# Layer one's normalisation moved from VectorE to ScalarE in the last phase of a two-layer graph network

## What was changed

ScalarE writes columns 1 to 255 of `nodes` with one activation per row tile, Identity with scale `rstd` and bias `shift`, in place of VectorE's subtract and multiply. GpSimd makes `shift` (minus mean times root) in `root`, and sets column 0 to 1.0. VectorE computes only the first feature of the core's own rows, and its scores wait for ScalarE. The lists of places are changed in part.

```diff
--- before.py
+++ after.py
@@ -223,16 +223,16 @@
 FREED = [None, None] + [POS["E", c - 2] for c in range(2, CHUNKS - 2)] + 2 * [POS["L", (CHUNKS - 1, 1)]]
 LEFT_ROW = POS["L", (2, 1)]
 
-RELU = [4, 6, 8, 11, 15, 19, 23, 26]
-ADD = [3, 7, 10, 10, 14, 18, 20, 25]
+RELU = [4, 6, 8, 11, 16, 19, 23, 26]
+ADD = [1, 11, 12, 12, 12, 19, 23, 26]
 STATS = [4, 6, 8, 11, 15, 19, 23, 26]
-NORM = [5, 8, 10, 13, 16, 20, 23, 27]
-HIGH = [6, 9, 14, 19, 21, 25, 25, 28]
-LOW = [7, 11, 15, 18, 23, 25, 27, 29]
-SCORES = [6, 8, 12, 14, 16, 21, 26, 27]
-BEND = [8, 10, 15, 19, 20, 24, 27, 29]
-EXPONENT = [9, 11, 15, 19, 23, 24, 27, 30]
-MASK = [9, 13, 15, 19, 23, 24, 28, 29]
+NORM = [5, 8, 10, 13, 16, 21, 25, 27]
+HIGH = [6, 8, 13, 18, 22, 25, 25, 29]
+LOW = [7, 11, 16, 18, 22, 25, 27, 29]
+SCORES = [5, 8, 13, 14, 16, 21, 26, 27]
+BEND = [7, 12, 14, 19, 20, 24, 27, 29]
+EXPONENT = [9, 13, 15, 19, 20, 24, 27, 29]
+MASK = [9, 13, 15, 20, 24, 24, 28, 29]
 OWN_DOTS = 17
 OWN_HALF = 27
 
@@ -334,6 +334,7 @@
         logit = sb("logit", [P, RT, 2])
         gate = sb("gate", [P, RT, 2])
         coef = sb("coef", [P, RT])
+        shift = sb("shift", [P, RT])
 
         bank_l = [psum("bank_l0"), psum("bank_l1")]
         bank_a = [psum("bank_a0"), psum("bank_a1")]
@@ -361,7 +362,7 @@
         hi_ready, lo_ready, unit_used = sem("hi_ready"), sem("lo_ready"), sem("unit_used")
         sums_ready = sem("sums_ready")
         kept = [sem("kept0"), sem("kept1")]
-        rep_ready, rows_ready = sem("rep_ready"), sem("rows_ready")
+        first_done, rep_ready, rows_ready = sem("first_done"), sem("rep_ready"), sem("rows_ready")
         turned, relu_done, added, stats_done = sem("turned"), sem("relu_done"), sem("added"), sem("stats_done")
         root_done, x1_ready = sem("root_done"), sem("x1_ready")
         x1hi_ready, x1sta_ready = sem("x1hi_ready"), sem("x1sta_ready")
@@ -773,15 +774,12 @@
             def normalise(to, r):
                 return dve.tensor_scalar(to, val[:, r, :], mv[:, r, 0:1], rstd[:, r:r + 1], ALU.subtract, ALU.mult)
 
-            def x1_rows(c):
-                dve.wait_ge(root_done, c + 1)
-                for r in range(RT):
-                    normalise(nodes[:, RT * c + r, :], r)
-                dve.drain()
-                if c == 0:
-                    dve.tensor_copy(own_first[:], nodes[:, 0:RT, 0:1])
-                    dve.drain()
-                dve.memset(nodes[:, RT * c:RT * c + RT, 0:1], 1.0).then_inc(x1_ready, 1)
+            def first_features():
+                dve.wait_ge(root_done, 1)
+                for r in range(RT):
+                    ins = dve.tensor_scalar(own_first[:, r, :], val[:, r, 0:1], mv[:, r, 0:1], rstd[:, r:r + 1], ALU.subtract, ALU.mult)
+                ins.then_inc(first_done, 1)
+                dve.wait_ge(x1_ready, 1)
 
             def dot(t, row, to):
 
@@ -796,6 +794,7 @@
                 ins.then_inc(left_ready, 1)
 
             def scores_right(c):
+                dve.wait_ge(x1_ready, c + 1)
                 for r in range(RT):
                     dot(RT * c + r, score_rows[:, 1, :], right[:, RT * c + r:RT * c + r + 1])
                 mine = slice(RT * c, RT * c + RT)
@@ -930,11 +929,9 @@
                 for c in range(CHUNKS):
                     if STATS[c] == q:
                         statistics(c + 1)
-                    if NORM[c] == q:
-                        x1_rows(c)
-                        dve.drain()
-                        if c == 0:
-                            scores_left()
+                    if c == 0 and NORM[c] == q:
+                        first_features()
+                        scores_left()
                     if LOW[c] == q:
                         x1_low(c)
                     if SCORES[c] == q:
@@ -1068,9 +1065,18 @@
                 act.wait_ge(turned, c + 1)
                 if c:
                     act.wait_ge(x1_ready, c)
+                if c == 1:
+                    act.wait_ge(first_done, 1)
                 for r in range(RT):
                     act.activation(val[:, r, :], bank_t[r // 2][:, (r % 2) * D:(r % 2 + 1) * D], ACT.Relu,
                                    scale=dinv[:, RT * c + r:RT * c + r + 1]).then_inc(relu_done, 1)
+
+            def x1_rows(c):
+
+                act.wait_ge(root_done, c + 1)
+                for r in range(RT):
+                    ins = act.activation(nodes[:, RT * c + r, 1:], val[:, r, 1:], ACT.Identity, scale=rstd[:, r:r + 1], bias=shift[:, r:r + 1])
+                ins.then_inc(x1_ready, 1)
 
             def x1_high(c):
                 act.wait_ge(x1_ready, c + 1)
@@ -1147,6 +1153,8 @@
                 for c in range(CHUNKS):
                     if RELU[c] == q:
                         relu(c)
+                    if NORM[c] == q:
+                        x1_rows(c)
                     if HIGH[c] == q:
                         x1_high(c)
                     if c == 0 and BEND[c] == q:
@@ -1229,8 +1237,15 @@
             def root(count, mine=slice(0, RT)):
                 pool.wait_ge(stats_done, count)
                 pool.tensor_scalar(var[:, mine], mv[:, mine, 1], EPS, None, ALU.add)
+                pool.tensor_scalar(shift[:, mine], mv[:, mine, 0], -1.0, None, ALU.mult)
                 pool.drain()
-                pool.tensor_tensor(rstd[:, mine], var[:, mine], half[:, mine], ALU.pow).then_inc(root_done, 1)
+                if count > CHUNKS:
+                    pool.tensor_tensor(rstd[:, mine], var[:, mine], half[:, mine], ALU.pow).then_inc(root_done, 1)
+                    return
+                pool.memset(nodes[:, RT * (count - 1):RT * count, 0:1], 1.0)
+                pool.tensor_tensor(rstd[:, mine], var[:, mine], half[:, mine], ALU.pow)
+                pool.drain()
+                pool.tensor_tensor(shift[:, mine], shift[:, mine], rstd[:, mine], ALU.mult).then_inc(root_done, 1)
 
             pool.wait_ge(eye_in, 16)
             diagonal(UNITS[START[0]])
```

## The program it belongs to

```python
def setup_inputs():      # what matters of it
    x = 0.5 + 0.2887 * normal((4096, 256))
    adj = (bernoulli(0.000976562, (4096, 4096)) or eye(4096)) * uniform((4096, 4096), 0.05, 1)
    # L0_gnn_weight, L1_gnn_W_sa, L1_gnn_W_gcnb: 256 x 256; a_sa: 1 x 512; Wa, Wb: 1 x 512; b_gcnb: 256

def layer0(x, adj, weight):
    dinv = (sum(adj, axis=1) + 1.0) ** (-0.5)
    aug = dinv[:, None] * (adj + eye(4096)) * dinv[None, :]
    return relu(aug @ x @ weight)

def layer1(x, adj_a, adj_b, W_sa, a_sa, W_gcnb, b_gcnb, Wa, ba, Wb, bb):   # both are adj
    attn_a = sigmoid(concatenate([adj_a @ x, x], axis=1) @ Wa.T + ba)
    attn_b = sigmoid(concatenate([adj_b @ x, x], axis=1) @ Wb.T + bb)
    h = x @ W_sa
    scores = (h @ a_sa[0, :256])[:, None] + (h @ a_sa[0, 256:])[None, :]
    e = where(adj_a != 0, exp(-leaky_relu(scores, 0.01)), 0.0)
    x_a = (e / (sum(e, axis=1, keepdims=True) + 1e-05)) @ h
    x_b = adj_b @ (x @ W_gcnb) + b_gcnb
    return sigmoid(attn_a * x_a + attn_b * x_b)

def reference(...):
    x = layernorm(x + layer0(x, adj, L0_gnn_weight))     # over the 256 features, eps 1e-05
    return layernorm(x + layer1(x, adj, adj, ...))
```

## Baseline

| what | value |
| --- | --- |
| median of 3 runs | 567.65 us (566.69 to 567.96) |
| profiled execution | 567.99 us |
| its span, slowest core | 566.2 us |
| spans of the 8 cores | 560.8 to 566.2 us |
| TensorE busy | 508.9 us (90%) |
| VectorE busy | 465.2 us (82%) |
| ScalarE busy | 320.3 us (57%) |
| GpSimd busy | 270.3 us (48%) |

### Its profile

How to read it: one execution, slowest core, us unless ns; L and a number is a source line. 1 busy time by engine, 2 the same in 40 slices (tenths; PEclk the granted TensorE clock), 3 DMA queues, 4 the chain that set the end, 5 groups by cost and what they waited for, 6 DMA issues and landing times.

```text
span 566.2 us, 6836 instructions; the slowest of 8 cores (560.8 to 566.2 us)
## 1 busy us (share of the span) xinstructions
PE 508.9 (90%) x2326; PEld 420.2 (74%) x2326; DVE 465.2 (82%) x646; ACT 320.3 (57%) x449; POOL 270.3 (48%) x205
## 2 busy tenths in 40 slices
PE   3079999799999999979999999999899999988894
PEld 3058777678888887858888888887688777866683
DVE  2798797698999999898688668489989999898835
ACT  2145875637692858645381575254868395856601
POOL 0182949598989989394071210045341634426001
PEclk9578999799999999979999999999999999999798
DMA  8999987997998799848658619984065383320000
GB/s 244 336 302 285 317 241 213 320 306 252 270 316 298 185 332 300 294 161 273 201 183 261 235 41 333 322 301 141 21 223 193 109 211 111 113 74 1 1 0 37
DMA packets 32674, 118.35 MB, mean 209 GB/s; under 512 B 4096, under 2 KB 5632, under 8 KB 29056
## 3 DMA queue, kind: packets, MB, share of 16 engines
q1 hardware_dynamic: 23424, 88.29, 46.9%
q10 hardware_dynamic: 9216, 29.63, 18.2%
HBM read 117.38 MB, written 0.52 MB: 208 GB/s over the span
## 4 chain that ended last, share of the span: by engine, by line
PE 49%; issue 15%; DVE 11%; POOL 8%; POOLq 6%; DMA 4%; ACT 3%; SPq 1%; DVEq 1%; ACTq 0%
PE bank_a L571 22%; PE bank_l L571 21%; POOL deg_left L1219 5%; DVE part_lo L713 4%; POOLq L1206 4%; PE bank_e L637 3%; DVE sta_lo L759 3%; DMA stay<-in_first 2%; DMA pieces<-in_rows 2%; DVE agg L727 2%; POOLq L1204 2%; SPq L478 1%; PE bank_e L571 1%; POOL deg_left L1202 1%; ACT pieces L1090 1%
## 5 line engine op out<-in xcount | busy, mean ns | idle before, releaser
L713 DVE TENSOR_TENSOR part_lo<-raw,part_hi 128x1024 fp32r<-128x1024 f32 (+1 forms) x109 | 172.2, 1585 | 20.3 <-ACT part_hi L1045 19.8
L1045 ACT ACTIVATE part_hi<-raw 128x1024 fp32r<-128x1024 f32 (+1 forms) x109 | 134.0, 1244 | 83.5 <-POOL raw L1189 20.1
L1202 POOL TENSOR_TENSOR deg_left<-deg_left,raw 128x512 f32<-128x512 f32 (+1 forms) x92 | 158.7, 1725 | 14.7 <-issue 6.0
L571 PE MATMUL bank_l<-part_hi,sta_hi 128*128 128x512 f32 x288 | 116.9, 406 | 13.1 <-DVE part_lo L713 9.3
L571 PE MATMUL bank_a<-part_hi,sta_hi 128*128 128x512 f32 x272 | 108.8, 400 | 11.6 <-DVE agg L727 6.3
L571 PE MATMUL bank_l<-part_hi,sta_lo 128*128 128x512 f32 x288 | 114.7, 399 | 0.0
L571 PE MATMUL bank_l<-part_lo,sta_hi 128*128 128x512 f32 x288 | 114.7, 399 | 0.0
L571 PE MATMUL bank_a<-part_hi,sta_lo 128*128 128x512 f32 x272 | 107.0, 393 | 0.0
L571 PE MATMUL bank_a<-part_lo,sta_hi 128*128 128x512 f32 x272 | 107.0, 393 | 0.0
L1219 POOL TENSOR_TENSOR deg_left<-deg_left,nodes 128x256 f32<-128x256 f32 x32 | 35.9, 1150 | 102.2 <-ACT deg_left L1072 102.2
L571 PEld LDWEIGHTS bank_l<-part_hi,sta_hi 128*128 128x128 f32 x288 | 55.7, 194 | 26.5 <-DVE part_lo L713 10.7
(11 more groups left out here) (128 smaller groups left out, 674.9 us busy)
## 6 DMA issues: line engine op xcount, KB each, us to landing
raw<-in_blocks SPq DMA_DIRECT2D x84, 512.0 KB, 6.9
pieces<-in_rows ACTq DMA_DIRECT2D x50, 512.0 KB, 7.1
raw<-in_blocks SPq DMA_DIRECT2D x16, 1024.0 KB, 7.6
raw<-in_own SPq DMA_DIRECT2D x8, 1024.0 KB, 4.9
nodes<-in_xt SPq DMA_DIRECT2D x6, 512.0 KB, 7.8
nodes<-in_first SPq DMA_DIRECT2D x6, 512.0 KB, 12.7
pieces<-in_first SPq DMA_DIRECT2D x4, 512.0 KB, 11.4
stay<-in_first SPq DMA_DIRECT2D x4, 512.0 KB, 14.5
```

Source lines behind the costliest of these rows:

```text
L571: ins = pe.matmul(banks[h][:], sta[:, s, h * P:(h + 1) * P], mov[:, cols], start=first and n == 0, stop=last and n == len(order) - 1)
L713: dve.tensor_tensor(made(part_lo, u), source(u), made(part_hi, u).bitcast(F32), ALU.subtract).then_inc(lo_ready, 1)
L1045: act.activation(made(part_hi, u), source(u), ACT.Copy).then_inc(hi_ready, 1)
L1202: ins = pool.tensor_tensor(to, p, q, ALU.add)
```

## Measured

The edit saved 0.94% of the run time.

The kernel after takes 562.38 us (560.5 to 562.82, 4 runs); beside it the kernel before took 567.17 us (565.78 to 567.96). The ratio is 0.9906, with a 95% interval from 0.989 to 0.9922: about 5.3 us faster. The forecast was 564.5 us. One of the five runs of the kernel with VectorE still loaded (587.37 us) was in a slower state, and its ratio is that of the other four, whose median is 571.63 us.

What follows compares the result with a forecast made beforehand. TensorE, fed through VectorE's low parts, was taken to bound the last phase, with at most 12 us to win. Terms 2.5 + 1 + 2 - 1 - 1 = 3.5 us less, rounded to 3: 564.5 us, range 559 to 569.

Steps and rivals of the forecast that it cites:

- Most of the freed VectorE time is slack: VectorE: about 16 us of normalisations, memsets and drains leave it, mostly slack, since it often waits for GpSimd's additions anyway.
- The seventh chunk gives 2.5 us, because wait and normalisation leave VectorE's path: Before the seventh chunk's low part: root wait 1.54 us and normalisation 1.39 us go; up to 2.5 us can be won.
- The strongest way to the other side: ScalarE stands at each normalisation, high parts come late, 1.2 us in three or four chunks: about 569 us; slower 0.24.
- The early chunk gives 1 us: The early chunk with the same order as the seventh should give about 1 us.
- Other places give 2 us: Elsewhere in the kernel, two more us expected, as VectorE's queue is shorter and relu starts sooner.
- The first chunk costs 1 us: First chunk: GpSimd's root, about 1.2 us longer, delays ScalarE and VectorE's scores; left scores came just in time; priced 1 us.
- The fifth chunk costs 1 us: Fifth chunk: layer two's low stationary stands behind the unit's own low part, 1.35 us, expected to show about 1 us.
- The last long wait stays as it is: TensorE's last long wait, 4.4 us, was expected to stay nearly as it is.

Runs made afterwards that it cites:

- the kernel with VectorE still loaded: The kernel after, with VectorE running four normalisation-shaped operations on its own scratch at each normalisation place, without waiting for the root: 572.15 us, ratio 1.0087.

## Looking back

### Why the prediction was right in the direction, and which steps failed

Forecast were 564.5 us and a gain of about 3 us; measured were 562.38 us against 567.17 us, 5.3 us by the ratio of 0.9906. The time lies in the range, but the sum came out so close by luck in part, because several terms missed in opposite directions.

**The main cause.** Two things together: VectorE no longer does the normalisation, and ScalarE does it far enough behind the relu not to stand for it. Moved to ScalarE at the old places, the kernel took 570.8 us (1.0059 of before). With the new places but VectorE normalising, it took 569.22 us (1.003): now ScalarE stands 6.92 us for VectorE's normalisation of the seventh chunk. With the move and only the sixth and seventh chunk's normalisation set later, from unit 20 to 21 and from 23 to 25, it took 563.82 us (0.9892); by the time between fixed events of the trace that is 2.9 of the 5.6 us gained, and the rest comes with the other lists of places. And with all of the change, but four operations per chunk of the same shape put back on VectorE, 15.0 us of work, it took 572.15 us (1.0087). What ends up shorter is TensorE's waiting for the low parts: between the transpositions of the first and the last finished chunk from 7.31 to 1.66 us in the mean of the cores.

**"Most of the freed VectorE time is slack."** This step failed. With 15.0 us of work put back on VectorE at the new places the kernel was about 10 us slower. Some of that is a wait at the first chunk which the kernel before did not have, so the 10 us say too much for what the freed time had cost there, but slack it is not.

**"The seventh chunk gives 2.5 us, because wait and normalisation leave VectorE's path."** The size was right, the wait of 2.52 us is gone, but the reason was half of it. The new places alone remove the wait too, with VectorE normalising, and pay for it later; and the move alone made it 4.40 us. The strongest way to the other side, as I had named it, that ScalarE stands still until the root comes back and holds up the high parts behind it, at 569 us, is what happens without the later place: 7.35 us of standing and 570.8 us. The sum had no term for the new lists.

**"The early chunk gives 1 us."** Right: its wait fell from 1.85 to 2.26 us, by core, to 1.10 to 1.15 us. The move does this alone: with the old places it was 1.04 to 1.08 us, and with the new places and VectorE normalising still 2.19 to 2.48 us.

**"Other places give 2 us."** They gave 1.3 us (sixth chunk, wait gone), 0.7 us (0.98 to 0.25 us), and about 2.7 us that were no wait at all: 137.88 minus 7.31 is 130.57 us of TensorE at work in that stretch, 129.53 minus 1.66 is 127.87 us. Most of that goes with the granted clock. On five of the eight cores of the kernel before, the clock that was not granted (one minus the granted clock, summed over the time) adds up to 3.4 us in this stretch, on the other three and on all cores of the kernel after to nothing; the mean is 2.1 us. A core of the kernel before (core 7), around the early chunk's wait, by the view of busy time in stretches (the last three columns are granted clock, DMA share and GB/s):

```profile
400.00:405.00 5.00, 2.74 (x13) 1.97 (x12) 4.93 (x11) 5.00 (x7) 1.52 (x3) 1.00 0.00 0
405.00:410.00 5.00, 5.00 (x16) 3.92 (x16) 5.00 (x5) 5.00 (x7) 0.00 (x0) 0.66 0.18 46
410.00:415.00 5.00, 5.00 (x28) 4.18 (x27) 4.17 (x6) 3.38 (x8) 1.33 (x2) 1.00 0.99 346
```

After a wait of 2.26 us the clock is 0.66 in the mean of 5 us, between the levels 1.00 and 0.50 (2.4 and 1.2 GHz), and 16 matmuls fall in them where 24 is usual. The second drop of these five cores follows the wait of 2.5 us at the seventh chunk. The length of the wait does not decide alone: another core (core 3) kept 1.00 after waits of 2.22 and 2.52 us. In the kernel after the waits of this stretch are at most 1.15 us, and the same core shows 1.00 there. The Trainium skill, page "TensorE: Matmul & The Clock Gate", section "Part 1: The HAM clock gate", names 1.2 GHz as the idle level of the clock; the level of 0.50 in these rows agrees with it.

**"The first chunk costs 1 us."** Less there, and more elsewhere: a new wait of 0.29 to 0.77 us on four of the eight cores, none on the others. It comes from the longer root: with the product of bias and root left out it was on none of the cores. That kernel took 559.87 us (0.9867), about 2 us less than the kernel after, so the product and its drain alone cost about 2 us, 0.8 us of it in the early chunk's wait, which fell from 1.13 to 0.29 us in the mean of the cores. The term was too small because the root became 1.9 us longer and not 1.2 us (at the fifth chunk from 1.41 to 3.34 us); of its new steps the product alone takes 1.49 us in the mean.

**"The fifth chunk costs 1 us."** Wrong in sign: the wait of about 1 us there, which three of the eight cores had, the slowest among them, vanished. The low stationary does stand behind the unit's low part now, and where VectorE still normalises at the new places TensorE waits 0.36 to 1.50 us for it. In the kernel after nothing waits there, since the addition in front of the statistics got faster and the whole row of steps ends sooner. The kernel before, GpSimd's four additions, and beside them VectorE:

```profile
436.98 6.22 POOL L1219 TENSOR_TENSOR deg_left<-deg_left,nodes 128x256 f32<-128x256 f32 x4 [16.29 <-ACT deg_left L1072]
...
437.39 1.76 DVE L807 TENSOR_TENSOR sta_lo<-nodes,sta_hi 128x1024 fp32r<-128x1024 f32 x1
439.07 2.83 DVE L814 SCALAR_TENSOR_TENSOR pieces<-raw,pieces 128x2048 f32<-128x2048 f32 x1
...
443.23 0.43 DVE L767 BATCH_NORM_STATS2 stats<-deg_left 128x6 f32<-128x256 f32 x1 [0.27 <-POOL deg_left L1219]
```

The kernel after at the same chunk:

```profile
437.15 2.82 POOL L1227 TENSOR_TENSOR deg_left<-deg_left,nodes 128x256 f32<-128x256 f32 x4 [16.40 <-ACT deg_left L1071]
...
434.87 2.29 DVE L813 SCALAR_TENSOR_TENSOR pieces<-raw,pieces 128x2048 f32<-128x2048 f32 x1
437.92 0.43 DVE L768 BATCH_NORM_STATS2 stats<-deg_left 128x6 f32<-128x256 f32 x1 [0.76 <-POOL deg_left L1227]
...
440.00 0.43 DVE L768 BATCH_NORM_STATS2 stats<-deg_left 128x6 f32<-128x256 f32 x1 [0.27 <-POOL deg_left L1227]
```

VectorE has finished the mask before the additions begin and stands idle, so they take 2.82 us and not 6.22 us, and VectorE's own start of the last statistics, 2.85 us after the first addition and not 6.25 us, confirms it. The prediction has no term for a faster addition.

**"The last long wait stays as it is."** On the slowest core yes, 4.4 us both times. But I had looked at that core only: on five of the eight the kernel before waited 2.5 to 2.8 us there. They are the five that had run at the lower clock, and they came to their last transposition about 2.4 us later after the first than the other three. Now all eight arrive early and wait 4.4 us. Core 7 again, first in the kernel before, then in the kernel after:

```profile
520.00:525.00 5.00, 2.51 (x12) 1.77 (x11) 4.69 (x9) 1.32 (x2) 0.75 (x1) 1.00 0.00 0
525.00:530.00 5.00, 5.00 (x16) 3.93 (x15) 5.00 (x3) 5.00 (x7) 0.00 (x0) 0.66 0.00 0
```

```profile
515.00:520.00 5.00, 0.82 (x2) 0.73 (x3) 4.81 (x7) 3.06 (x4) 1.40 (x1) 0.75 0.00 0
520.00:525.00 5.00, 5.00 (x14) 3.90 (x14) 5.00 (x4) 4.97 (x8) 0.00 (x0) 0.57 0.02 5
```

The clock falls in both, but in the kernel after over more of the time, 0.75 and 0.57 against 1.00 and 0.66. The stretch to the end is 2.75 us longer in the mean: 1.2 us more waiting, and 1.3 us more of the clock not granted. That is the largest term I missed. The wait ends with VectorE's work for the last chunk: with the last normalisation and scores one unit later it left this place, a wait of 3.26 us came one unit on, and the stretch was 1.89 us shorter.

### What to carry to other kernels

When a step moves to an engine with idle time, ask first where in that engine's order it will stand: a step that needs an answer from two other engines must stand so far behind its question that the answer is there, or everything behind it waits too. The same holds for a step that stays and is only set later: the engine that needs its result then stands for it. Give the places of the moved step a term of their own in a forecast, since here two numbers decided between 0.6% slower and 1.1% faster. A wait that is shortened upstream can be paid again at the next fixed chain, and the other cores of the profile show how much of that wait is hidden before the change.

### What the runs showed of the hardware

A small step of GpSimd can take as long as the VectorE instruction beside it. Timeline of GpSimd and VectorE in the kernel after, at the last chunk's root:

```profile
505.75 2.18 POOL L1239 TENSOR_SCALAR var<-mv 128x4 f32<-128x4 f32 x1 [2.39 <-DVE mv L771]
508.00 1.06 POOL L1240 TENSOR_SCALAR shift<-mv 128x4 f32<-128x4 f32 x1
...
505.58 2.26 DVE L714 TENSOR_TENSOR part_lo<-raw,part_hi 128x2048 fp32r<-128x2048 f32 x1
507.76 1.22 DVE L806 TENSOR_TENSOR sta_lo<-nodes,sta_hi 128x1024 fp32r<-128x1024 f32 x1
...
512.77 0.43 DVE L786 CUSTOM_DVE_ANT_0 product<-nodes,score_rows 128x256 f32<-128x256 f32 x1 [3.79 <-ACT nodes L1078]
```

Four numbers per partition take 0.23 to 0.48 us at the other chunks, but 2.18 and 1.06 us here, and each ends just after the VectorE subtraction beside it (507.93 after 507.84, 509.06 after 508.98). The product of bias and root has a like spread, 0.20 us at the last chunk, where VectorE stood idle, and 1.49 us in the mean. The root itself, a power of four numbers per partition, took 1.04 us at every chunk. VectorE pays too: its mask took 2.29 us alone and 2.83 us beside the additions. The Trainium skill, page "SBUF — State Buffer", section "Who interferes with whom", says that a VectorE instruction with two SBUF inputs contends with a GpSimd instruction that reads SBUF. These rows agree with it. The spans of GpSimd are rough; the starts of the steps one after the other (505.75, 508.00 and, for the next step, 509.18 us) tell the same.
